# A gated delta-rule layer: 64x64 products on four quarters of the array, and a new order of the slot

**Trace summary.** One profiled execution on the slowest core, in us unless ns is written; L12 is line 12 of the kernel. 1 busy time (PEld: TensorE's weight loads), 2 busy tenths in 40 slices (PEclk: granted clock), 3 DMA queues, 4 the chain that ended last, 5 costly groups with the idle time before them and its releaser, 6 DMA issues.

```text
span 2585.2 us, 78722 instructions
## 1 busy us (share of the span) xinstructions
PE 2510.6 (97%) x23918; PEld 2131.3 (82%) x23918; DVE 2101.2 (81%) x5343; ACT 1550.6 (60%) x5335; POOL 1692.1 (65%) x4565
## 2 busy tenths in 40 slices
PE   4799999999999999999999999999999999999996
PEld 3688888888888888888888888888888888888885
DVE  3788888888888888888888888888888888888888
ACT  1566666656666666666666666666666666666662
POOL 0676666666666666666666666666666666666664
PEclk9999999999999999999999999999999999999998
DMA  3221121211212121121212112121211212121121
GB/s 127 44 52 40 39 54 40 50 44 35 52 43 50 43 47 41 41 50 44 47 42 52 37 44 48 42 52 39 54 36 42 52 39 52 42 50 40 39 50 39
DMA packets 406620, 120.89 MB, mean 47 GB/s; under 512 B 307065, under 2 KB 384713, under 8 KB 406345
## 3 DMA queue, kind: packets, MB, share of 16 engines
q1 hardware_dynamic: 401992, 103.76, 18.1%
q10 hardware_dynamic: 4608, 16.91, 2.0%
HBM read 71.35 MB, written 44.90 MB: 45 GB/s over the span
## 4 chain that ended last, share of the span: by engine, by line
PE 96%; DVE 2%; issue 1%; ACT 0%; DMA 0%; POOL 0%; SPq 0%; POOLq 0%; DVEq 0%; ACTq 0%
PE bank L338 20%; PE bank L332 14%; PE bank L356 11%; PE bank L422 10%; PE bank L344 10%; PE bank L495 9%; PE bank L458 4%; PE bank L385 4%; PE bank L398 3%; PE bank L414 3%; PE bank L487 2%; PE bank L449 2%; PE bank L466 2%; PE bank L386 1%; PE bank L305 1%
## 5 line engine op out<-in xcount | busy, mean ns | idle before, releaser
L942 POOL TENSOR_TENSOR prod<-lanes,tl 32x14 f32<-32x14 f32 (+6 forms) x1820 | 517.8, 285 | 142.5
L946 POOL TENSOR_TENSOR tl<-tl,prod 32x14 f32<-32x14 f32 (+6 forms) x1820 | 500.5, 275 | 142.6
L338 PE MATMUL bank<-xw,wh 128*128 (+1 forms) x2096 | 534.5, 397 | 15.5 <-issue 7.9
L338 PEld LDWEIGHTS bank<-xw,wh 128*128 128x128 f32 x2096 | 374.5, 189 | 88.5 <-issue 10.7
L740 DVE SCALAR_TENSOR_TENSOR cv<-bank,wh,cv 128x256 f32<-128x256 f32 x786 | 366.6, 480 | 59.0 <-ACT cv L563 49.7
L563 ACT ACTIVATE ckq<-bank,wh 128x256 f32<-128x256 f32 x262 | 124.0, 473 | 403.4 <-PE bank L338 403.4
L740 DVE SCALAR_TENSOR_TENSOR ckq<-bank,wh,ckq 128x256 f32<-128x256 f32 x786 | 354.4, 479 | 6.8 <-ACT ckq L563 2.1
L932 POOL TENSOR_TENSOR tl<-lanes,cst 32x256 f32<-32x256 f32 x130 | 108.9, 838 | 320.0 <-DMA lanes<-m_rows 320.0
L344 PE MATMUL bank<-state,kq 128*128 128x256 f32 x1024 | 275.9, 392 | 0.0
L917 POOL TENSOR_TENSOR gm<-gr,cst 128x512 f32<-128x512 f32 x131 | 167.1, 1275 | 164.0 <-DVE os L820 110.0
L422 PE MATMUL bank<-xw,wh 128*128 (+1 forms) x1048 | 260.9, 390 | 0.0
(11 more groups left out here) (132 smaller groups left out, 5983.7 us busy)
## 6 DMA issues: line engine op xcount, KB each, us to landing
gr<-g_rows SPq DMA_DIRECT2D x132, 256.0 KB, 3.2
m_rows<-mp SPq DMA_DIRECT2D x130, 256.0 KB, 2.3
mp<-cst SPq DMA_DIRECT2D x1040, 4.0 KB, 1.8
tu<-from_lanes SPq DMA_DIRECT2D x1032, 8.0 KB, 1.7
wh<-wall ACTq DMA_DIRECT2D x16, 776.0 KB, 4.3
from_lanes<-tl SPq DMA_DIRECT2D x258, 32.0 KB
lanes<-m_rows SPq DMA_DIRECT2D x130, 32.0 KB, 1.9
wo<-wout ACTq DMA_DIRECT2D x16, 256.0 KB, 2.6
```

Source lines behind the costliest of these rows:

```text
L338: last = nc.tensor.matmul(bank(g, NB, WIN), w[:, n, k, :], xw[:, cx, k, :, :], start=k == 0, stop=k == KT - 1)
L942: nc.gpsimd.tensor_tensor(part, bc(lanes[:, j, j + 1:], 2, j), bc(tl[:, 0, j, 0:j], 1, n), ALU.mult).then_inc(g_step, 1)
L946: nc.gpsimd.tensor_tensor(tl[:, 0, j + 1:, 0:j], tl[:, 0, j + 1:, 0:j], part, ALU.subtract).then_inc(g_step, 1)
```

**Starting point.**

| what | value |
| --- | --- |
| time, median of 3 runs | 2588.04 us (2588.02 to 2588.32) |
| the profiled execution's own time | 2587.5 us |
| its span | 2585.2 us |
| granted TensorE clock, mean | 0.995 |
| TensorE matmul busy | 2510.6 us (97%) |
| VectorE busy | 2101.2 us (81%) |
| ScalarE busy | 1550.6 us (60%) |
| GpSimd busy | 1692.1 us (65%) |
| TensorE's share of the chain that ended last | 96% |
| of it, the 64x64 products of the helper `tiles` | 11% |

**Task.**

```
for t in range(S):
    state = state * exp(g_t)
    kv_mem = einsum('bhkv,bhk->bhv', state, k_t)
    delta = (v_t - kv_mem) * b_t
    state = state + outer(k_t, delta)
    out_t = einsum('bhkv,bhk->bhv', state, q_t)
out = out * rsqrt(mean(out*out) + eps) * norm_w * silu(z)
y = einsum('bsv,hv->bsh', out, Wout)
```

**Modification.** The helper `tiles` becomes `quarters`: it issues for each unit the products in which a half's rows lead to the same half of the output, and directly behind them those that lead to the other half. The crossed results lie in a second bank, with the partitions exchanged, and are evicted from there by instructions on 64 partitions. The third product on `vn` writes to the lower partitions of bank 6 instead of the upper ones of bank 1. The q state product opens the slot, the k state product comes behind the transposes of the output, and the square is made behind the state product of the update instead of at the end of the slot. The scaling of the output by `rstd` is four instructions of ScalarE instead of one of VectorE. The gate and some convolution taps stand later in VectorE's sequence. Some evictions of ScalarE stand in another order. The lists of semaphore names are left out here.

```diff
 
                 halves = (slice(0, HB), slice(HB, P))
 
-                def tiles(g, done, *products):
+                def quarters(own, other, done, straight, crossed):
 
                     for u in range(U):
-                        for n, left, right in products:
-                            for h in halves:
-                                last = nc.tensor.matmul(ps[g % 8][h, HB * (U * n + u):HB * (U * n + u + 1)],
-                                                        left(u, h), right(u, h), start=True, stop=True)
+                        at = slice(HB * u, HB * (u + 1))
+                        for g, (left, right), to in ((own, straight, halves), (other, crossed, halves[::-1])):
+                            for h, o in zip(halves, to):
+                                last = nc.tensor.matmul(ps[g][o, at], left(u, h), right(u, h), start=True, stop=True)
                     last.then_inc(done, 1)
+
+                if do3:
+
+                    pe.wait_ge(d_s, U * m3 + 1)
+                    times_state(7, 1, p_qs)
 
                 if steady and r == 1:
...
                 project(2, 0, p_k)
 
                 wait(pe, d_mp, 4 * m1)
+                if do3:
+                    pe.wait_ge(a_on, m3 + 1)
                 project(4, 1, p_q)
                 if do3:
-
-                    pe.wait_ge(d_on, m3 + 1)
-                    pe.wait_ge(a_n, m3 + 1)
-                    times_state(5, 0, p_ks)
 
                     pe.wait_ge(in_x, 16)
                     pe.wait_ge(d_vn, m3 + 1)
                     pe.wait_ge(d_kd, m1)
+                    pe.wait_ge(d_acc, m3 + 1)
                     top = halves[0]
                     for u in range(U):
                         for h in halves:
                             nc.tensor.matmul(ps[1][h, HB * u:HB * (u + 1)], vn[h, 1, u], vn[h, 0, u], start=True, stop=True)
-                        last = nc.tensor.matmul(ps[1][top, HB * (U + u):HB * (U + u + 1)], vn[top, 0, u], vn[top, 1, u],
+                        last = nc.tensor.matmul(ps[6][HB:P, HB * (U + u):HB * (U + u + 1)], vn[top, 0, u], vn[top, 1, u],
                                                 start=True, stop=True)
                     last.then_inc(p_x, 1)
 
-                    times_state(7, 1, p_qs)
-
                     to_channels(m3)
 
+                    times_state(5, 0, p_ks)
+
                     pe.wait_ge(in_x, 16)
-                    pe.wait_ge(a_xt, m3 + 1)
-                    pe.wait_ge(d_acc, m3 + 1)
+                    pe.wait_ge(a_x1, m3 + 1)
                     for u in range(U):
                         last = nc.tensor.matmul(ps[6][HB:P, HB * u:HB * (u + 1)], mp[0:HB, r3, u, 0, HB:P], uf[0:HB, u, P:P + HB],
                                                 start=True, stop=True)
                     last.then_inc(p_w, 1)
 
-                if do3:
                     pe.wait_ge(a_xt, m3 + 1)
                     pe.wait_ge(a_xl, m3 + 1)
                 project(9, 2, p_v0)
...
                     pe.wait_ge(a_vt, U * m1)
                     pe.wait_ge(blocks_out, 16 * NBLK * (m2 + 1))
                     pe.wait_ge(zeroed, 16 * NBLK * (m2 + 1))
+                    pe.wait_ge(d_og, m3 + 1)
                     units(11, p_y, lambda u: uf[:, u, 0:P], lambda u: dl[:, u])
 
                 if do2:
...
                     if not steady:
                         pe.wait_ge(blocks_out, 16 * NBLK * (m2 + 1))
                         pe.wait_ge(zeroed, 16 * NBLK * (m2 + 1))
-                    tiles(13, p_n, (0, lambda u, h: mp[h, r2, u, 0, h], lambda u, h: tu[h, e2, 0, u]),
-                          (1, lambda u, h: tu[h, e2, 0, u], lambda u, h: mp[h, r2, u, 0, h]))
+                    quarters(5, 0, p_n, (lambda u, h: mp[h, r2, u, 0, h], lambda u, h: tu[h, e2, 0, u]),
+                             (lambda u, h: tu[h, e2, 0, u], lambda u, h: mp[h, r2, u, 0, h]))
 
                 if do3:
                     pe.wait_ge(a_y, m3 + 1)
...
                 if do3:
                     pe.wait_ge(a_o1, 4 * (m3 + 1))
                     units(15, p_up, lambda u: kd[:, r3, u], lambda u: ys[:, u])
+
+                if do2:
+                    pe.wait_ge(in_x, 16)
+                    pe.wait_ge(a_n, m2 + 1)
+                    quarters(0, 5, p_sq, (lambda u, h: nn[h, 0, u], lambda u, h: tu[h, e2, 1, u]),
+                             (lambda u, h: nn[h, 1, u], lambda u, h: nn[h, 0, u]))
 
                 pe.wait_ge(d_z, m1 + 1)
                 for b in range(NB):
...
                         pe.wait_ge(in_wo, loop[0] * 16 + 32)
                     out_project(m3)
 
-                if do2:
-                    pe.wait_ge(in_x, 16)
-                    wait(pe, d_og, m3 + 1)
-                    pe.wait_ge(a_n, m2 + 1)
-                    tiles(16, p_sq, (0, lambda u, h: nn[h, 0, u], lambda u, h: tu[h, e2, 1, u]),
-                          (1, lambda u, h: nn[h, 1, u], lambda u, h: nn[h, 0, u]))
-
             def to_channels(m):
 
-                pe.wait_ge(d_on, m + 1)
+                pe.wait_ge(a_on, m + 1)
                 for u in range(U):
                     last = nc.tensor.transpose(bank(8, U, P)[:, u], os_[:, u], ident)
                 last.then_inc(p_ot, 1)
...
         @block.scalar
         def _(act):
 
+            act.wait_ge(in_c, 16 * 5)
+            nc.scalar.activation(os_[:], bc(cst[:, C_ZERO:C_ZERO + P], 1, U), ACT.Copy).then_inc(a_on, 1)
             act.wait_ge(pre_d, 3)
             nc.scalar.activation(ea, ta, ACT.Exp, scale=-1.0).then_inc(pre_a, 1)
             act.wait_ge(pre_a, 1)
...
                         act.dma_start(wo[:], wout[loop[0]]).then_inc(in_wo, 16)
                 tap0(0, ckq[:, :, 0, :], 2, p_k, d_kq)
                 tap0(1, ckq[:, :, 1, :], 4, p_q, d_kq)
+                if do3:
+                    copy(uf[top, :, P:P + HB], by_unit(part(6, low, 1, 2)), p_x, a_x1, m3)
+                    copy(uf[top, :, 0:HB], by_unit(part(1, top, 0, 1)), p_x, a_xt, m3)
+                    copy(uf[low, :, HB:P], by_unit(part(1, low, 0, 1)), p_x, a_xl, m3)
                 if steady or mb >= 0:
 
                     wait(act, p_vt, mb + 1)
...
                     for u in range(U):
                         nc.scalar.activation(vt[:, rb, u], bank(19, U, P)[:, u], ACT.Copy, scale=nk[:, u:u + 1]).then_inc(a_vt, 1)
                 if do3:
-                    planes = uf[top].rearrange("p u (n c) -> p n u c", n=3)[:, 0::2]
-                    copy(planes, part(1, top, 0, 2).rearrange("p (n u c) -> p n u c", n=2, u=U), p_x, a_xt, m3)
-                    copy(uf[low, :, HB:P], by_unit(part(1, low, 0, 1)), p_x, a_xl, m3)
                     copy(wx[low], by_unit(part(6, low, 0, 1)), p_w, a_w, m3, -1.0)
+                tap0(2, cv[:, :, 0, :], 9, p_v0, d_v)
+                tap0(3, cv[:, :, 1, :], 10, p_v1, d_v)
+                act.wait_ge(d_cvk, m1 + 1)
+                act.wait_ge(d_cvq, m1 + 1)
+                nc.scalar.activation(kq[:, r1], ckq[:], ACT.Tanh, scale=0.5).then_inc(a_thkq, 1)
+                if do3:
+                    copy(uf[top, :, HB:P], by_unit(part(6, top, 1, 2)), p_xo, a_xo, m3)
                     act.wait_ge(p_ot, m3 + 1)
                     act.wait_ge(p_qs, m3 + 1)
                     for u in range(U):
                         nc.scalar.activation(os_[:, u], bank(7, U, P)[:, u], ACT.Copy,
                                              scale=si[:, r3, 2, u:u + 1]).then_inc(a_o1, 1)
-                tap0(2, cv[:, :, 0, :], 9, p_v0, d_v)
-                tap0(3, cv[:, :, 1, :], 10, p_v1, d_v)
-                act.wait_ge(d_cvk, m1 + 1)
-                act.wait_ge(d_cvq, m1 + 1)
-                nc.scalar.activation(kq[:, r1], ckq[:], ACT.Tanh, scale=0.5).then_inc(a_thkq, 1)
-                if do3:
-                    copy(uf[top, :, HB:P], by_unit(part(6, top, 1, 2)), p_xo, a_xo, m3)
                     act.wait_ge(d_og, m3 + 1)
                 act.wait_ge(p_z, m1 + 1)
                 nc.scalar.activation(zs[:, r1], bank(12, U, P), ACT.Tanh, scale=0.5).then_inc(a_thz, 1)
                 if do3:
                     copy(ys[:], bank(11, U, P), p_y, a_y, m3, -1.0)
                 if do2:
-                    copy(nn[:].rearrange("p n u c -> p (n u c)"), bank(13), p_n, a_n, m2, -1.0)
+                    act.wait_ge(p_n, m2 + 1)
+                    nc.scalar.activation(nn[:, 0].rearrange("p u c -> p (u c)"), bank(5, 1, HB * U)[:, 0], ACT.Copy, scale=-1.0)
+                    nc.scalar.activation(nn[top, 1].rearrange("p u c -> p (u c)"), part(0, low, 0, 1), ACT.Copy, scale=-1.0)
+                    nc.scalar.activation(nn[low, 1].rearrange("p u c -> p (u c)"), part(0, top, 0, 1), ACT.Copy,
+                                         scale=-1.0).then_inc(a_n, 1)
                 act.wait_ge(d_cv0, m1 + 1)
                 act.wait_ge(d_cv1, m1 + 1)
                 nc.scalar.activation(vch[:], cv[:], ACT.Tanh, scale=0.5).then_inc(a_thv, 1)
...
                 wait(act, d_mp, 4 * m1)
```

(55 more changed lines are left out.)

**Estimate beforehand.** TensorE was taken to bound the kernel. Overlapping quads in three product groups save at most 1.6 us a slot, counted as 1.15 us or 147 us in all, giving 2440 us, range 2390 to 2565.

**Effect.** Faster: a run takes 4.1% less time than it did.

| kernel | time, us | range | ratio to before |
| --- | --- | --- | --- |
| before | 2588.03 | 2587.13 to 2588.32 | |
| changed | 2482.52 | 2480.73 to 2484.12 | 0.9593, interval 0.9576 to 0.9609 |

The account below looks back on a forecast made before the run.

Parts of the forecast that it names:

- That TensorE bounds the kernel: Whole kernel: TensorE busy for 97% of the span, VectorE 81%, ScalarE 60%; a change counts by what it takes from TensorE.
- Four quarters work at once: Inverse's first product, square and products on vn: overlapping quads instead of pairs, saving 0.54, 0.54 and 0.53 us a slot.
- The size, 1.15 us a slot of an upper bound of 1.6: TensorE's three product groups: at most 1.6 us a slot (206 us, 2382 us); counted 1.15 us, 147 us in all.
- Doubt about weight loads and issue: TensorE's product groups: weight loads and issue must run at twice their present rate, so the full 1.6 us was doubted.
- the start-up of a group: TensorE's product groups: a start-up of each group stays, so less than the full 1.6 us a slot was counted.
- New waits priced at nothing: VectorE: 1.29 us idle before the output sum alone, so a slot of 17.9 us is still longer than its work.
- the evictions of the first product lie behind other work: Inverse's first product: its three evictions lie behind other TensorE work; no size given.
- The scaling moved to ScalarE and the three-part sum on vn: VectorE: vn sum, one instruction of 0.68 us, becomes three, ending perhaps 0.5 us later; output scaling of like size leaves.
- The way to the other side: Quarters on the same rows take turns, quads save nothing, late gate holds TensorE 0.5 us a slot: 2650 us; slower 0.13.

**Why the prediction was right.**

**That TensorE bounds the kernel: right.** It had no time to spare (97% busy) and the same count of instructions now takes 128.7 us less busy time.

**Four quarters work at once: right, and the main cause of the result.** With the order, waits and evictions of the changed kernel kept, and only the quarters taken back to two, the kernel took 2614.25 us instead of 2482.52. The placement alone is worth 131.7 us, 1.03 us of each of 128 slots, more than the whole measured gain of 105.5 us (2588.03 to 2482.52 us); all the rest of the change, on two quarters, costs 27.2 us against the kernel before. The Trainium skill says in "TensorEngine Tiling (Array Packing)", section "Key Properties", that different tiles can load weights and multiply in parallel; the trace agrees for float32 quarters of 64x64, with sixteen products in 0.63 us instead of 1.08. In the middle of a group four products pass in 0.12 us, the time in which two passed before.

**The size, 1.15 us a slot of an upper bound of 1.6: near for the products, too large for the slot.** The forecast counted on 147 us in all and 2440 us for the kernel; 105.5 us and 2482.52 us were measured, inside its range. The groups themselves shrank by 0.45, 0.45 and 0.32 us, together 1.22, a little more than was counted. Doubt about weight loads and issue was one of the two grounds for going below 1.6, and that was not what took the rest: beyond a fixed start and end of each group, by estimate 0.15 us, the rate did double. The other ground, the start-up of a group, holds. What came off in the end was 0.89 us of an undisturbed slot and 0.82 us a slot of the kernel's time.

**New waits priced at nothing: wrong, and this is the step that failed.** The forecast let VectorE off because it had idle time enough over the slot. Two waits arose all the same, at single places. One: the last q tap and the gate stood behind v taps that waited 1.07 us for ScalarE; the z projection and the y product started 0.13 to 0.15 us after VectorE had ended them. That took 0.31 us of each slot, read from the distances between TensorE's starts, and 1.22 less 0.31 is the slot's 0.89 within 0.02 us. With these two put ahead of the v taps the distances were those of the kernel before again and the kernel took 2457.13 us, 25.4 us less. Two: once a head the load of the output weights met the move of `mp` to memory (3.59 us instead of 2.3), and the chain of block inverse, `rstd` and scaled output held up the q projection by up to 1.3 us. With that load issued later the kernel took 2467.40 us, 15.1 us less. The forecast had also said that the evictions of the first product lie behind other work. Those do, but the eviction of `ys` beside it does not: the next product began 0.05 us after it ended, and the group's saving was 0.32 us instead of 0.45.

**The scaling moved to ScalarE and the three-part sum on vn: held, with a limit.** The sum took 1.28 us instead of 0.68 and ended 0.23 us before the products on vn started, which follow the q projection directly: no wait. But the scaled output became the last link of the second wait above. What the move is worth by itself was not run; it is part of the 27.2 us above.

**The way to the other side**, quarters that take turns together with a late gate, was half real: tap and gate were late, by 0.31 us a slot together and not 0.5; the quarters do not take turns. A kernel on two quarters in the new order is indeed slower than before, by 1.0%.

**What stays open.** Why the kernel on two quarters loses 27.2 us to the kernel before is only read: TensorE's starts lie as far apart in it as in the changed kernel (0.74, 1.94 and 1.06 us where the kernel before has 0.61, 1.83 and 0.98). So the loss reads as the late tap and gate, but moving them on two quarters was not tried. Once a head the kernel before had a slot longer by 0.42 us, which the change removed; why, no run shows. And the two mends were made one at a time: with the tap and the gate early, the wait for the scaled output grew from 15.4 to 20.0 us in all, so what both together would give is not known.

**What to carry to other kernels.**

Where small float32 products bound TensorE, count the quarters that neighbouring instructions use: a product whose result may land on other partitions can be placed on an idle quarter, and the price is an eviction that reads exchanged partitions. The order of issue matters as much as the placement: with the same quarters filled two at a time, all straight products and then all crossed ones, 67.5 us of the gain were lost. After such a saving, look again at every wait that used to have slack of the size saved, and at the loads that happen once in a long while; here a late tap and gate cost 25 us and an ill-timed load 15 us, and each was mended by moving one or two instructions in an engine's sequence.

**What the runs showed of the hardware.**

Two quarters that read the same 64 partitions, with different data, overlap as fully as two that read different ones: with them filled in turn four products pass in 0.12 us, and with only the two quarters on different partitions in use it was two. In the timeline of weight loads of the changed kernel the loads of the four quarters also interleave at starts 0.01 to 0.05 us apart:

```profile
1245.39 0.14 PEld L357 LDWEIGHTS bank<-tu,nn 64*64 64x64 f32 x2
1245.41 0.14 PEld L357 LDWEIGHTS bank<-nn 64*64 64x64 f32 x2
1245.45 0.14 PEld L357 LDWEIGHTS bank<-tu,nn 64*64 64x64 f32 x2
1245.46 0.14 PEld L357 LDWEIGHTS bank<-nn 64*64 64x64 f32 x2
```

Eight weight loads and eight matmul instructions pass here in 0.12 us. And an instruction of VectorE on 64 partitions x 256 elements took as long as one on 128 x 256, 419 and 417 ns on average (415 and 415 in the kernel on two quarters, without the exchange of partitions). So an eviction that is split by partitions pays for each part as for a whole one.
